# Attention heads as two float32r parts in 64-row stacks, two to a tile, with a product of zeros in each step with scores by key

**Profile.** One profiled execution on the slowest core, in us unless ns is written; L12 is line 12 of the kernel. 1 busy time (PEld: TensorE's weight loads), 2 busy tenths in 40 slices (PEclk: granted clock), 3 DMA queues, 4 the chain that ended last, 5 costly groups with the idle time before them and its releaser, 6 DMA issues.

```text
span 185.0 us, 2892 instructions; the slowest of 8 cores (180.0 to 185.0 us)
## 1 busy us (share of the span) xinstructions
PE 160.8 (87%) x1127; PEld 96.0 (52%) x1127; DVE 91.0 (49%) x247; ACT 64.6 (35%) x109; POOL 38.4 (21%) x64
## 2 busy tenths in 40 slices
PE   7485799997779899999999999875966998899993
PEld 2374646653363444443443445514655765389882
DVE  0479789727379502111121021065597646554864
ACT  2063626555092015022022203678523362164000
POOL 2299940000100300000000000015999000100000
PEclk9999579999979999999999999998798899999999
DMA  5769999999920019999999999700000000000000
GB/s 132 179 184 368 312 329 319 349 308 319 285 80 0 2 46 298 244 282 313 342 328 331 292 352 341 287 13 0 0 0 5 0 4 0 0 0 4 0 28 28
DMA packets 5341, 31.01 MB, mean 168 GB/s; under 512 B 1360, under 2 KB 2000, under 8 KB 3152
## 3 DMA queue, kind: packets, MB, share of 16 engines
q1 hardware_dynamic: 5328, 30.83, 52.7%
HBM read 30.56 MB, written 0.26 MB: 167 GB/s over the span
## 4 chain that ended last, share of the span: by engine, by line
PE 56%; DVE 19%; DMA 11%; ACT 5%; SPq 3%; issue 2%; POOL 1%; POOLq 0%; DVEq 0%; ACTq 0%
PE ps L999 13%; PE ps L1078 9%; DMA wso_s<-in_ws_out 7%; PE ps L1023 5%; DMA bv_s<-in_bv 4%; PE ps L858 4%; PE ps L783 3%; PE ps L840 3%; PE ps L842 3%; PE ps L770 2%; PE ps L976 2%; PE ps L810 2%; PE ps L1010 2%; DVE top L671 2%; DVE mx L567 2%
## 5 line engine op out<-in xcount | busy, mean ns | idle before, releaser
L999 PE MATMUL ps<-gu_s,k_t 128*64 128x512 f32 x128 | 30.5, 600 | 0.0
L770 PE MATMUL ps<-zerosb 128*128 128x512 bf16 x87 | 26.5, 417 | 4.2 <-DVE zerosb L617 1.0
L457 ACT ACTIVATE probs<-ps 128x512 f32<-128x512 f32 (+1 forms) x32 | 17.3, 545 | 23.4 <-PE ps L844 14.4
L695 DVE TENSOR_TENSOR probs<-probs,ps 128x512 f32<-128x512 f32 x8 | 5.5, 688 | 34.2 <-PE ps L999 32.7
L338 POOL TENSOR_SCALAR rs<-mv 128x2 f32<-128x2 f32 x4 | 0.8, 192 | 99.3 <-DVE mv L542 99.3
L840 PE MATMUL ps<-q_t,k_t 99*128 99x256 bf16 (+1 forms) x64 | 16.2, 268 | 0.1
L770 PEld LDWEIGHTS ps<-zerosb 128*128 128x128 bf16 x87 | 7.9, 105 | 16.1 <-POOL rs L339 2.2
L492 ACT ACTIVATE probs<-ps 128x512 f32<-128x512 f32 x8 | 4.8, 600 | 32.0 <-PE ps L999 32.0
L842 PE MATMUL ps<-mT,head_row 128*128 128x256 bf16 x64 | 15.6, 268 | 0.0
L1023 PE MATMUL ps<-wd_s,probs 128*64 128x256 f32 x128 | 15.2, 381 | 0.0
L999 PEld LDWEIGHTS ps<-gu_s,k_t 128*64 128x64 f32 x128 | 8.3, 136 | 12.4 <-issue 11.7
(11 more groups left out here) (207 smaller groups left out, 293.4 us busy)
## 6 DMA issues: line engine op xcount, KB each, us to landing
gu_s<-in_gate_up SPq DMA_DIRECT2D x8, 2048.0 KB, 18.6
wd_s<-in_down SPq DMA_DIRECT2D x8, 1024.0 KB, 20.5
w_s<-in_w SPq DMA_DIRECT2D x1, 2048.0 KB, 15.1
wsi_s<-in_ws_in SPq DMA_DIRECT2D x1, 512.0 KB, 11.0
w_s<-in_w1s SPq DMA_DIRECT2D x1, 512.0 KB, 11.5
ctxT_s<-in_ctxT SPq DMA_DIRECT2D x1, 256.0 KB, 2.8
wk_s<-in_wk SPq DMA_DIRECT2D x1, 256.0 KB, 3.0
xs<-in_x SPq DMA_DIRECT2D x1, 256.0 KB, 4.7
```

The costliest lines, as they stand in the source:

```text
L457: act.activation(probs[g % 2][:, h, 0:width], bank(SCORE_K[h % 2])[:, 0:width], ACT.Exp).then_inc(a["p_ok"], 1)
L770: pe.matmul(bank(b).rearrange("p (a b) -> p a b", a=4), zerosb[:], bcast(zerosb[:], 1, 4), start=True, stop=True, skip_group_check=True)
L999: last = pe.matmul(bank(banks[j % 2])[64 * e:64 * e + 64, :], xin[:, d, 2 * pair + e, :], gu_s[j % GU_SLOTS][:, w, e, d, :], start=(d == 0 ...
```

**Old kernel.**

| what | before |
| --- | --- |
| time, median of 2 runs | 185.65 us (185.47 to 185.82) |
| the profiled execution's own time | 186.75 us |
| its span, slowest core | 185.0 us (180.0 to 185.0 over the cores) |
| mean granted TensorE clock, by core | 0.953 to 0.981 |
| PE busy | 160.8 us, 87% |
| DVE busy | 91.0 us, 49% |
| ACT busy | 64.6 us, 35% |
| POOL busy | 38.4 us, 21% |
| moved by DMA | 31.01 MB |
| granted clock, 22.9 to 26 us | 0.55 |
| granted clock, 26 to 46 us | 1.00 |
| granted clock, 126 to 131 us | 0.71 |

**Computes.**

```python
x = x + tanh(g_xattn[0]) * L0_xattn(layernorm(x), ctx, ctx)      # x, ctx: 8 x 256 x 256, 16 heads of 16
x = x + tanh(g_ffn[0])   * L0_ffn(layernorm(x))                  # experts that choose 64 tokens each
x = x + tanh(g_xattn[1]) * L1_xattn(layernorm(x), ctx, ctx)      # no weights, causal
x = x + tanh(g_ffn[1])   * L1_ffn(layernorm(x))                  # 8 experts, best 2 by token

def L0_xattn(x_q, x_k, x_v, mask):
    q, k, v = heads(x_q @ Wq.T + bq), heads(x_k @ Wk.T + bk), heads(x_v @ Wv.T + bv)
    scores = q @ k.T / 4 - 10000 * (1 - mask)
    return softmax(scores) @ v

def L1_xattn(Q, K, V):
    scores = where(tril, heads(Q) @ heads(K).T / 4, lowest)
    return softmax(scores) @ heads(V)
```

**Modification.** Queries and keys are cut into two float32r parts. Three part products are stacked (48 rows), with rows for the mask, and padded to 64, so that two heads fill a tile of 128 partitions and one float32 transpose turns two heads. Scores products use 64 rows each: with a lag of 7 heads the product by query and the product by key of one step lie in opposite halves. Minus the maximum is added by one product over both key tiles, and the causal terms of both tiles by one product; all those have 128 rows. Each step with scores by key begins with one product of zeros over the bank. In layer 0 the biases come as one row in `vecs` and are added by products with a row of ones (`spread`); the bank of the projected values, the order of loads and queues, and who copies which part from PSUM change too. In layer 1 six of the high weight pieces come before the query parts on ScalarE, and eight after them. The diff, cut to its core:

```diff
-PRODUCTS = 6 * W
-ROWS = (PRODUCTS + 3, PRODUCTS)
+PRODUCTS = 3 * W
+STACK = 64
+VECS = 3 * D + NE1 + 4
-LAG = 6
-WARM_START, WARM, WARM_ROUND = 7, 3, 3
+LAG = 7
+WARM_START, WARM, WARM_ROUND = 14, 3, 3
...
-QUERIES_BY = ("dve", "act", "act", "act")
-KEYS_BY = (("act", "dve", "act", "dve"), ("act", "act", "act", "act"))
+QUERIES_BY = ("act", "dve", "act", "act")
+KEYS_BY = (("dve", "act", "dve", "dve"), ("act", "act", "act", "act"))
+Q_STACK = (slice(0, 2), 2)
+K_STACK = (slice(0, 3, 2), 1)
...
-        q_nat = sb("q_nat", [P, NH, TT, ROWS[0]], BF16)
-        q_t = sb("q_t", [P, NH, S], BF16)
+        q_nat, k_nat = sb("q_nat", [P, TT, NH, STACK]), sb("k_nat", [P, TT, NH, STACK])
+        q_t = sb("q_t", [P, NH // 2, S], F32R)
...
+        def of_pair(n):
+            return n // 2, slice(STACK * (n % 2), STACK * (n % 2) + STACK)
...
         @block.sync
-            sp.dma_start(ctxT_s[:], ctxT).then_inc(loaded["ctxT"], 16)
-            sp.dma_start(wk_s[:], wk).then_inc(loaded["wk"], 16)
             sp.dma_start(xs[:], x).then_inc(loaded["x"], 16)
-            sp.dma_start(bk_s[:], bk.partition_broadcast(P)).then_inc(loaded["bk"], 16)
             sp.dma_start(wq_s[:], wq).then_inc(loaded["wq"], 16)
             sp.dma_start(maski[:], mask).then_inc(loaded["mask"], 16)
-            for dst, src in ((graw[:, 0:2], g_xattn), (graw[:, 2:4], g_ffn)):
-                sp.dma_start(dst, src.partition_broadcast(P)).then_inc(loaded["gains"], 16)
-            for dst, src in ((bq_s, bq), (bv_s, bv)):
-                sp.dma_start(dst[:], src.partition_broadcast(P)).then_inc(loaded["bias"], 16)
...
         @block.scalar
+            def high(layer, what, t, src):
+                nat, which = ((q_nat, Q_STACK), (k_nat, K_STACK))[what == "k"]
+                act.activation(stacked(nat, t, which[0]).bitcast(F32R), bcast(heads(src), 2, 2), ACT.Copy)\
+                   .then_inc(A[layer][what + "_hi"], 1)
...
+            act.dma_start(ck_s[:], ck).then_inc(loaded["ck"], 16)
+            act.wait_ge(zeros_ok, 2)
+            act.dma_start(vecs[0:1, :], vectors).then_inc(loaded["vecs"], 16)
...
-            for i, (raw, part_of) in enumerate(PIECES):
-                if i == 0:
-                    act.wait_ge(loaded["w2"], 16)
-                    act.wait_ge(up_ps, CHUNKS - 3)
-                elif i == 4:
-                    act.wait_ge(loaded["w1"], 48)
-                    act.wait_ge(up_ps, CHUNKS)
-                    act.wait_ge(down_ps, CHUNKS - 2)
-                act.activation(part_of[HI], raw, ACT.Copy).then_inc(w_hi, 1)
-            act.wait_ge(A[1]["q32_ok"], TT)
-            act.wait_ge(A[0]["qt_ps"], NG)
-            copies(1, "q", q32, rq, q_nat, Q_PLACES, TWO_HALVES)
+            def high_parts(first, last):
+                for i, (raw, part_of) in enumerate(PIECES):
+                    if first <= i < last:
+                        if i == 0:
+                            act.wait_ge(loaded["w2"], 16)
+                            act.wait_ge(up_ps, CHUNKS - 3)
+                        elif i == 4:
+                            act.wait_ge(up_ps, CHUNKS)
+                            act.wait_ge(down_ps, CHUNKS - 2)
+                        elif i == 2 * NE1 // 2:
+                            act.wait_ge(loaded["w1"], 48)
+                        act.activation(part_of[HI], raw, ACT.Copy).then_inc(w_hi, 1)
+
+            high_parts(0, 6)
+            for t in range(TT):
+                act.wait_ge(A[1]["q32_ok"], t + 1)
+                high(1, "q", t, q32[:, t, :])
+            take_q(1)
+            high_parts(6, len(PIECES))
             attention(1)
...
         @block.vector
-            parts(dve, chain, 0, "k", k32, rk, k_nat, K_PLACES, ALL_HEADS)
...
-            parts(dve, chain, 0, "q", q32, rq, q_nat, Q_PLACES, TWO_HALVES)
+            def low(layer, what, t, src):
+                nat, which = ((q_nat, Q_STACK), (k_nat, K_STACK))[what == "k"]
+                dve.wait_ge(A[layer][what + "_hi"], t + 1)
+                dve.tensor_tensor(stacked(nat, t, which[1]).bitcast(F32R), heads(src), stacked(nat, t, 0), ALU.subtract)\
+                   .then_inc(A[layer][what + "_lo"], 1)
...
         @block.tensor
+            def turn_stack(nat, g, t, b):
+                for j in range(2):
+                    h = GH * g + 2 * j
+                    last = pe.transpose(bank(b)[:, j * S + t * P:j * S + (t + 1) * P], nat[:, t, h:h + 2, :].rearrange("p h r -> p (h r)"), ident[:])
+                return last
...
+                def by_query(n, t):
+                    p, of = of_pair(n)
+                    keys = (S, (t + 1) * P)[layer]
+                    return pe.matmul(bank(SCORE_Q[n % 2])[:, t * (S, P)[layer]:][:, 0:keys], q_t[of, p, t * P:(t + 1) * P], kt[of, p, 0:keys],
+                                     start=(t == 0), stop=(layer == 0), skip_group_check=True)
+
+                def by_key(n, t):
+                    p, of = of_pair(n)
+                    lo = (0, t * P)[layer]
+                    return pe.matmul(bank(SCORE_K[n % 2])[:, t * S:t * S + S - lo], kt[of, p, t * P:(t + 1) * P], q_t[of, p, lo:S],
+                                     start=(t == 0), stop=False, skip_group_check=True)
+
+                def minus_maxima(n):
+                    g, row, to = n // GH, head_row[:, n % GH, :], bank(SCORE_K[n % 2])
+                    if layer == 0:
+                        return pe.matmul(to.rearrange("p (t s) -> p t s", t=TT), row, bcast(mT[:, g, :], 1, TT), start=False, stop=True,
+                                         skip_group_check=True)
+                    pe.matmul(to[:, 0:S], row, mT[:, g, :], start=False, stop=False, skip_group_check=True)
+                    return pe.matmul(to[:, S:S + P], row, mT[:, g, P:S], start=False, stop=False, skip_group_check=True)
+
+                def hide(b, causal):
+                    to = bank(b).rearrange("p (t s) -> p t s", t=TT)[:, :, 0:P]
+                    return pe.matmul(to, identb[:], bcast(causal[:], 1, TT), start=False, stop=True, skip_group_check=True)
...
+                def step(n, m):
+                    if n is not None:
+                        before_by_query(n)
+                    if m is not None:
+                        before_by_key(m)
+                        keep_warm(1, SCORE_K[m % 2])
+                    if n is not None:
+                        by_query(n, 0)
+                    if m is not None:
+                        by_key(m, 0)
+                    if n is not None:
+                        last = by_query(n, 1)
+                    if m is not None:
+                        by_key(m, 1)
+                    if n is not None:
+                        if layer:
+                            last = hide(SCORE_Q[n % 2], causal_q)
+                        last.then_inc(a["a_ps"], 1)
+                    if m is not None:
+                        last = minus_maxima(m)
+                        if layer:
+                            last = hide(SCORE_K[m % 2], causal_k)
+                        last.then_inc(a["b_ps"], 1)
...
+                for n in range(NH + LAG):
+                    m = n - LAG
+                    step(n if n < NH else None, m if m >= 0 else None)
+                    if 0 < n < LAG and layer == 0:
+                        values_piece(n - 1)
+                    elif 0 < n < LAG:
                         keep_warm(1, SCORE_K[1])
+                    if m >= GH and m % GH == 1:
+                        values(m // GH - 1)
+                    if n % GH == 0 and 0 < n <= NH:
+                        turn_maxima(n // GH - 1)
...
+            def spread(dst, row, first, n, start=True):
+                return pe.matmul(dst, ones_row[:, row, :], vecs[:, first:first + n], start=start, stop=not start, skip_group_check=True)
```

More of the change, by code:

```diff
@@ L198, in bank16 @@
             return ps[:, i, :].bitcast(BF16)
-        loaded = {n: sem(f"loaded_{n}") for n in ("x", "ctxT", "wk", "wv", "bk", "wq", "bias", "gains", "mask", "gate0", "ctx",
+        loaded = {n: sem(f"loaded_{n}") for n in ("x", "ck", "wv", "wq", "vecs", "mask", "gate0", "ctx",
                                                   "gate1", "w2", "w1")}
@@ L243, in rows_of @@
[L243 to L262, removed]
@@ L354, in _ @@
             chain.then(pool.tensor_scalar(maskr[:, 1, :], maskr[:, 0, :], 10000.0, -10000.0, ALU.mult, ALU.add))
[L355 to L363, removed]
+            ready()
+            chain.then(pool.tensor_copy(k_nat[:, :, :, PRODUCTS].bitcast(F32R), bcast(maskr[:, 1, :], 2, NH)))
+            pool.tensor_tensor(k_nat[:, :, :, PRODUCTS + 1].bitcast(F32R), bcast(maskr[:, 1, :], 2, NH), k_nat[:, :, :, PRODUCTS],
+                               ALU.subtract).then_inc(A[0]["k_mask"], 1)
             const(pool.memset(head_row[:], 0.0))
-            const(pool.memset(mT[:], 0.0))
+            const(pool.memset(mparts[:], 0.0))
             ready()
-            for i in range(2):
+            for first in (0, 2):
```

(134 more changed lines are left out.)

267 lines of the change are left out of this document (110 added, 157 removed).

**Outcome.** Slower: a run takes 7.1% more time than it did.

| kernel | median us | against the kernel before | 95% interval |
| --- | --- | --- | --- |
| before | 185.31 | 1 | |
| changed | 198.83 | 1.0713 | 1.0673 to 1.0753 |

A forecast was written before the change was run, and what follows sets the result against it. Two stages were taken to decide: the preparation chains ahead of the first and second attention, with steps held by ScalarE and VectorE. 185.65 - 5.7 - 3.8 + 0.8 = 176.9 us, range 171.5 to 182 us.

The forecast's parts named there:

- The step that failed: Inside an attention step: if opposite-half scores products overlap, the 0.22 us zeros product takes what they free; step stays at 0.64/0.67 us.
- The zeros: In each attention step with scores by key: the added zeros product, 0.22 us, takes what overlapping scores products free.
- One more lag step between the two kinds of scores: In each layer's attention: one more lag step counted as lost, 0.4 us a layer.
- The start: Before the first attention: projected queries at 12 us instead of 14, cheaper cutting, fewer transposes; start near 17.2 us, 5.7 us earlier.
- Ahead of the second attention: Before the second attention: query parts precede eight weight pieces and a load; start at about 127.2 us, 3.8 us less.
- The other side that I named: Attention steps: no overlap, slow float32r, 0.3 us more in each of 32; lower clock adds 4 us: 190.5 us; slower 0.04.

**Why the prediction was wrong.**

I forecast 176.9 us, with 171.5 to 182 us as the range and 0.87 for faster; the kernel took 198.83 us against 185.31, 7.1% slower.

**Main cause.** The two attentions take 16.6 us more (7.2 and 9.4 in the traces). The larger part is that each step goes from 64-row products to 128-row ones and back. With every product of a step over 64 rows, and also with every one over 128 rows, the kernel took 188.88 and 188.69 us: 10.0 and 10.1 us less than the 198.83, from opposite edits that both take the switch away. Not all of that is the switch: the first edit lets more products overlap, and with the second the granted clock of the second attention is higher. Between cores at the same or nearly the same clock the second edit gives 3.8 us in the first attention (28.65 to 24.9) and 2.6 in the second (31.7 to 29.1), 6.4 us for the switch less what the overlap saves. The second part is the product of zeros in each step: 4.4 us when it was taken from the kernel with 128-row products (188.69 to 184.34), 4.7 us when it was put alone into the kernel before (185.11 to 189.82). The third part is the clock: in the second attention five cores of the changed kernel, the slowest among them, were at 0.85 and took up to 34.6 us, the other three at 0.95 and took 31.7, so about 3 us of the traced 9.4 go with the lower clock.

With 128-row products and without the zeros the kernel took 184.34 us, within half a per cent of the kernel before. So the rest of the change did not bring the 8.7 us that I forecast for it either: the shorter preparations are there, but at a like clock the two attentions still take about 3 us more than before (22.8 and 26.9 us, against a mean of 21.4 and 25.1).

**The step that failed: "If they overlap, the added zeros product (0.22 us) takes what they free, and the step stays at the 0.64 us of ScalarE and 0.67 us of VectorE".** I put the 32 steps with scores by key at no cost. They do overlap: the two scores products start within 0.01 us of each other. But a step of the first attention takes 0.97 us. I had summed streamed columns, 0.21 for the pairs, 0.21 for the maxima and 0.22 for the zeros. The missing 0.33 us show in the starts of the kernel with the zeros taken out, where L770 is a 64-row scores product and L784 the 128-row one that adds minus the maximum:

```profile
33.51 0.28 PE L770 MATMUL ps<-k_t,q_t 64*128 64x256 f32 x1
...
33.72 0.39 PE L784 MATMUL ps<-mT,head_row 128*128 128x512 bf16 x1
34.04 0.38 PE L770 MATMUL ps<-k_t,q_t 64*128 64x256 f32 x1
```

A 64-row product of 256 columns holds back the 128-row product for 0.21 us where its columns stream in 0.11; that one, 0.21 us long, holds back the next 64-row pair for 0.32; and the pair that enters first delays the second to 0.23 instead of 0.11 us. About 0.1 us in each of three places, against 0.21 us that the overlap saves. Where a step holds only two scores products, with none in the opposite half, it took 0.97 us with 64 rows and 0.68 us with 128 rows, at full clock: 0.29 us for the same products. The row overlap was bought at a loss. The Trainium skill, "TensorEngine Tiling (Array Packing)", section "Tiling Modes", says that changing the tiling mode, not merely the tile, drains TensorE. The trace agrees, with about 0.1 us at each of the two edges. The 0.1 us before the second pair has no change of height in front of it, and its cause stays open. I had the diff with `head_row`, `mT` and the zeros at full height beside the half-height slices, and never asked what alternating them costs. The kernel before had only one such alternation, around the values' column tiles after each group of four heads.

**The zeros.** I set them against what the overlap frees. In the kernel before, TensorE filled its steps: a group of four heads took 4.08 us with hardly a wait. Anything added to such a step is paid, unless it buys clock. It bought little: the mean granted clock over the cores stayed between 0.967 and 0.973 with the zeros in the kernel before, 0.957 to 0.970 without. In the changed kernel it was 0.961 to 0.972 with and 0.949 to 0.957 without, so with half-height products the zeros return part of their cost by the clock. Without them that kernel took 193.52 us, 5.3 us less; in the traces 3.1 us came back in the first attention but only 1.0 in the second, whose clock then stood at its lower level for 12 us.

**One more lag step between the two kinds of scores, +0.4 us a layer.** The direction was right and the size was not. Between the first scores product and the first product with the maxima the first attention took 5.05 us before and 7.7 us after. There the half-height scores alternate with full-height pieces of the values' projection; with 128-row scores it was 6.0 us, so 1.7 us of the growth is the switch.

**The start, -5.7 us.** I forecast the projected queries at 12 us, from loading x first and from biases that are no longer broadcast. Right in kind, 3.3 us in the traces (22.70 to 19.42). The mis-sized term is that time of the queries, 15.1 us. x, now first, was there at 6.96 us, and at 6.45 before. The context and the key weights became one transfer of 512 KB on another queue, which landed at 7.12 us; the two separate ones let the key projection start at 4.37 us before. No run separates the merging from the queue. The normed tokens were ready at 9.78 us, but TensorE turned them only from 11.97 us, after the key projection, the biases' products and six products of zeros that the change adds there; the zeros alone took 1.29 us of the chain.

**Ahead of the second attention, -3.8 us.** Right: 10.33 us became 6.82, 3.5 us less. The query parts stand before eight of the weight pieces and their load, and sixteen transposes take 1.75 us where 32 took 3.32. The expert stage moved as a whole and kept its length, 76.33 and 76.36 us, also as forecast.

**The other side that I named**, 190.5 us from halves that don't overlap, slow float32r and 4 us of lower clock, had the right size of cost in a step, 0.3 us, and about the right size for the clock, but the wrong reasons for the step; that its size came near is luck. The halves do overlap, and float32r is not slow at 128 columns: with 128-row products one of 128 columns was followed by the next product after 0.07 us.

**What stays open.** Why the granted clock of the second attention differs. In one execution of the changed kernel it was 0.95 on three cores and 0.85 on five. It fell after TensorE had waited 1.53 us for the parts of the maxima, but the kernel before waits there for 1.43 us and was at 0.93 on six cores. With every product of a step over 64 rows it was 0.77 on seven cores, with scores over 128 rows 1.00 on five. Whether overlapped halves win anything here is not shown either: the kernel with every product of a step over 64 rows was run only with the zeros, and took 3.5 us more than the kernel before.

**What to carry to other kernels.**

Before overlapping products in row halves, look at what stands between them: here one switch of height there and back cost about 0.3 us, more than the 0.21 us that two overlapped pairs of 256 columns save. Before adding a product to keep TensorE's clock up, see whether the step has a gap on TensorE; here it had none, and 32 products cost 4 to 5 us. When loads are merged, the first consumer waits for the whole transfer: here it started at 7.17 us instead of 4.37, though the merged load also went over another queue.

**What the runs showed that I had not expected.**

- When all products of a step are over 64 rows, zeros, maxima and scores of opposite halves overlap as well: TensorE did a step in 0.50 us where the mixed heights took 0.98 us.
- Half-height scores products went with a lower granted clock. Mean over all cores, by run: 0.961 to 0.972 with them and 0.982 to 0.988 with the same products at full height; without the zeros, 0.949 to 0.957 and 0.978 to 0.987. In the traces it shows in the second attention; in the first the clock was 1.00 on every traced core either way.
- Two half-height products alone take as long between two 128-row ones as two overlapped pairs: 0.43 us in the last steps, 0.44 us in the full ones.
